# Counters, wait points and matmul order of a GRU recurrence regrouped, on one core

### What is the reference?

```python
def gru(x_seq, W_ih, W_hh, b_ih, b_hh):          # x_seq: 1250 x 512
    H = W_hh.shape[1]                            # 512
    pre_i = x_seq @ W_ih.T + b_ih
    def step(h, pi):
        ph = h @ W_hh.T + b_hh
        r = jax.nn.sigmoid(pi[:H] + ph[:H])
        z = jax.nn.sigmoid(pi[H:2 * H] + ph[H:2 * H])
        n = jnp.tanh(pi[2 * H:] + r * ph[2 * H:])
        h_new = (1.0 - z) * n + z * h
        return (h_new, h_new)
    ...
...
h = jax.nn.relu(gcn_conv(x, edge_index, W1, b1, N))
h = jax.nn.relu(gcn_conv(h, edge_index, W2, b2, N))
h = gru(h, W_ih, W_hh, b_ih, b_hh)
return h @ W_fc + b_fc
```

### Which lines change?

Outside the GRU, one counter of the planning stage is replaced by four named ones, with the same waits. In the GRU, the five counters of the input columns become two: one for half 0, raised once when its last column (n) is in, and one for half 1, raised three times a step. The counters of the high and low part of each half become one, raised twice a step, so that the values waited for are 2t and 3t plus constants. On TensorE, half 0's first product now waits for all columns of half 0; of the n products of half 1 four instead of two come before half 1's new state is needed; and the high products of gate z with half 1's state move from in front of the low wait to behind the r products. On VectorE, half 1's f32 update now comes before its high part. On GpSimd the order of two waits changes.

```diff
--- before.py
+++ after.py
@@ -309,8 +309,8 @@
                 for u in range(2):
                     t = 2 * i + u
                     for c in range(2):
+                        pool.wait_ge(s(f"gru_state{c}"), 2 * t + 3)
                         pool.wait_ge(s(f"gru_upd{c}"), t + 1)
-                        pool.wait_ge(s(f"gru_high{c}"), t + 2)
                         new, start = (a.rearrange("p (j a) -> p j a", a=4) for a in (upd[:, 1 - u, c], upd_add[:, c]))
                         pool.tensor_tensor(start[:, :, 1:3], new[:, :, 2:3].broadcast_to([P, 2, 2]), signs[:].rearrange("p (j a) -> p j a", a=2), ALU.mult).then_inc(s(f"gru_fresh{c}"), 1)
                         pool.tensor_copy(r1[:, 2 * c:2 * c + 2, bass.ds(t, 1)], upd[:, 1 - u, c, 2:8:4]).then_inc(s(f"gru_kept{c}"), 1)
@@ -499,36 +499,34 @@
             with pe.Fori(0, N // 2) as i:
                 for u in range(2):
                     t = 2 * i + u
-                    pe.wait_ge(s("gru_high0"), t + 1)
-                    pe.wait_ge(s("gru_put_r0"), t + 1)
-                    gru_gate(u, 0, 0, 0, part=1)
-                    pe.wait_ge(s("gru_put_nz0"), t + 1)
-                    gru_gate(u, 0, 0, 2, part=1)
-                    gru_gate(u, 0, 0, 1, part=1)
-                    pe.wait_ge(s("gru_low0"), t + 1)
+                    pe.wait_ge(s("gru_state0"), 2 * t + 1)
+                    pe.wait_ge(s("gru_put0"), t + 1)
+                    for g in range(3):
+                        gru_gate(u, 0, 0, g, part=1)
+                    pe.wait_ge(s("gru_state0"), 2 * t + 2)
                     for g in range(3):
                         gru_gate(u, 0, 0, g, part=0)
-                    pe.wait_ge(s("gru_put_r1"), t + 1)
+                    pe.wait_ge(s("gru_put1"), 3 * t + 1)
                     gru_gate(u, 1, 0, 0)
-                    pe.wait_ge(s("gru_put_n1"), t + 1)
-                    gru_gate(u, 1, 0, 2, every[:1])
-                    pe.wait_ge(s("gru_high1"), t + 1)
-                    for g in range(3):
+                    pe.wait_ge(s("gru_put1"), 3 * t + 2)
+                    gru_gate(u, 1, 0, 2, every[:2])
+                    pe.wait_ge(s("gru_state1"), 2 * t + 1)
+                    for g in (0, 2):
                         gru_gate(u, 0, 1, g, part=1)
-                    pe.wait_ge(s("gru_low1"), t + 1)
-                    for g in range(3):
-                        gru_gate(u, 0, 1, g, part=0).then_inc(s(f"gru_{'rzn'[g]}_mm0"), 1)
+                    pe.wait_ge(s("gru_state1"), 2 * t + 2)
+                    gru_gate(u, 0, 1, 0, part=0).then_inc(s("gru_r_mm0"), 1)
+                    gru_gate(u, 0, 1, 1).then_inc(s("gru_z_mm0"), 1)
+                    gru_gate(u, 0, 1, 2, part=0).then_inc(s("gru_n_mm0"), 1)
                     gru_gate(u, 1, 1, 0).then_inc(s("gru_r_mm1"), 1)
-                    gru_gate(u, 1, 0, 2, every[1:])
+                    gru_gate(u, 1, 0, 2, every[2:])
                     gru_gate(u, 1, 1, 2).then_inc(s("gru_n_mm1"), 1)
-                    pe.wait_ge(s("gru_put_z1"), t + 1)
+                    pe.wait_ge(s("gru_put1"), 3 * t + 3)
                     gru_gate(u, 1, 0, 1)
                     gru_gate(u, 1, 1, 1).then_inc(s("gru_z_mm1"), 1)
             for c in range(2):
                 pe.wait_ge(s(f"gru_kept{c}"), N + 2)
-            for columns in ("r0", "nz0", "r1", "n1", "z1"):
-                pe.wait_ge(s(f"gru_put_{columns}"), N + 1)
+                pe.wait_ge(s(f"gru_put{c}"), (N + 1) * (1, 3)[c])
             pe.wait_ge(s("wfc_in"), 16)
             rows_product("fc", 4, r1, w_fc, before=lambda t: turn("fc", t - 3, 0) if t >= 3 else None)
             for t in range(NT - 3, NT):
@@ -705,11 +703,11 @@
                 columns = psum[:, 4 * c + 2, 3:8:4] if g == 2 else psum[:, 4 * c + g, 2:6:3]
                 return nc.scalar.copy(columns, big[:, bass.ds(t * 12 + c * 6 + 2 * g, 2)])
-            put(0, 0, 0).then_inc(s("gru_put_r0"), 1)
+            put(0, 0, 0)
             put(0, 0, 1)
-            put(0, 0, 2).then_inc(s("gru_put_nz0"), 1)
+            put(0, 0, 2).then_inc(s("gru_put0"), 1)
             for g in (0, 2, 1):
-                put(0, 1, g).then_inc(s(f"gru_put_{'rzn'[g]}1"), 1)
+                put(0, 1, g).then_inc(s("gru_put1"), 1)
             with act.Fori(0, N // 2) as i:
                 for u in range(2):
                     t = 2 * i + u
@@ -729,16 +727,16 @@
                     gate_r(0)
                     gate_z(0)
-                    put(t + 1, 0, 0).then_inc(s("gru_put_r0"), 1)
+                    put(t + 1, 0, 0)
                     gate_n(0)
                     gate_r(1)
                     put(t + 1, 0, 1)
-                    put(t + 1, 0, 2).then_inc(s("gru_put_nz0"), 1)
-                    put(t + 1, 1, 0).then_inc(s("gru_put_r1"), 1)
+                    put(t + 1, 0, 2).then_inc(s("gru_put0"), 1)
+                    put(t + 1, 1, 0).then_inc(s("gru_put1"), 1)
                     gate_n(1)
                     gate_z(1)
-                    put(t + 1, 1, 2).then_inc(s("gru_put_n1"), 1)
-                    put(t + 1, 1, 1).then_inc(s("gru_put_z1"), 1)
+                    put(t + 1, 1, 2).then_inc(s("gru_put1"), 1)
+                    put(t + 1, 1, 1).then_inc(s("gru_put1"), 1)
             take_turned("fc", 0)
             take_cols("l1agg", 0, r1, None)
             for f in range(KT):
@@ -989,8 +987,7 @@
                 link(v.tensor_copy(psum[:, 4 * c + 2, 2:8:4], bhhc[:, 8 + 2 * c:10 + 2 * c]))
             dve.sem_inc(s("gru_init"), 1)
             for c in range(2):
-                dve.sem_inc(s(f"gru_high{c}"), 1)
-                dve.sem_inc(s(f"gru_low{c}"), 1)
+                dve.sem_inc(s(f"gru_state{c}"), 2)
                 dve.sem_inc(s(f"gru_fresh{c}"), 1)
             def scan_rz(t, c, g):
@@ -1010,22 +1007,21 @@
                 dve.wait_ge(s(f"gru_fresh{c}"), t + 1)
             def high_part(u, c):
-                v.tensor_tensor_scan(h16[:, 1 - u, c, 0:16:2], upd_mul[:, c], upd_add[:, c], 0.0, ALU.mult, ALU.add).then_inc(s(f"gru_high{c}"), 1)
+                v.tensor_tensor_scan(h16[:, 1 - u, c, 0:16:2], upd_mul[:, c], upd_add[:, c], 0.0, ALU.mult, ALU.add).then_inc(s(f"gru_state{c}"), 1)
             def update(t, u, c):
                 dve.wait_ge(s(f"gru_kept{c}"), t + 1)
                 v.tensor_tensor_scan(upd[:, 1 - u, c], upd_mul[:, c], upd_add[:, c], 0.0, ALU.mult, ALU.add).then_inc(s(f"gru_upd{c}"), 1)
-            def low_part(t, made, u, c):
-
-                dve.wait_ge(s(f"gru_upd{c}"), t + 1)
-                dve.wait_ge(s(f"gru_high{c}"), made)
-                v.tensor_tensor(h16[:, 1 - u, c, 7:16:8], upd[:, 1 - u, c, 3:8:4], h16[:, 1 - u, c, 6:16:8], ALU.subtract).then_inc(s(f"gru_low{c}"), 1)
+            def low_part(t, u, c):
+
+                for last in ("upd", "state") if c == 0 else ("state", "upd"):
+                    dve.wait_ge(s(f"gru_{last}{c}"), t + 1 if last == "upd" else 2 * t + 3)
+                v.tensor_tensor(h16[:, 1 - u, c, 7:16:8], upd[:, 1 - u, c, 3:8:4], h16[:, 1 - u, c, 6:16:8], ALU.subtract).then_inc(s(f"gru_state{c}"), 1)
             with dve.Fori(0, N // 2) as i:
                 for u in range(2):
                     t = 2 * i + u
-                    made = nc.vector.compute_val(t + 2)
                     scan_rz(t, 0, 0)
                     scan_rz(t, 0, 1)
                     scan_n(t, 0)
@@ -1033,13 +1029,13 @@
                     arrived(t, 0)
                     high_part(u, 0)
                     update(t, u, 0)
-                    low_part(t, made, u, 0)
+                    low_part(t, u, 0)
                     scan_n(t, 1)
                     scan_rz(t, 1, 1)
                     arrived(t, 1)
+                    update(t, u, 1)
                     high_part(u, 1)
-                    update(t, u, 1)
-                    low_part(t, made, u, 1)
+                    low_part(t, u, 1)
             for t in range(NT):
                 dve.wait_ge(s("fc_done"), t + 1)
...
```

More of the change, by code:

```diff
@@ L245, in _ @@
             sp.dma_start(*w_rows(wslot(1), io["l1_W2"])).then_inc(s("l1w2_in"), 16)
-            for columns in ("r0", "nz0", "r1", "n1", "z1"):
-                sp.wait_ge(s(f"gru_put_{columns}"), N + 1)
+            for c in range(2):
+                sp.wait_ge(s(f"gru_put{c}"), (N + 1) * (1, 3)[c])
             sp.dma_start(l1_bias, io["l1_b1"].partition_broadcast(P)).then_inc(s("l1b1_in"), 16)
@@ L377, in _ @@
             pe.wait_ge(s("const"), 9)
-            pe.wait_ge(s("plan"), 1)
+            pe.wait_ge(s("edges_f"), 1)
             for a in range(3):
@@ L382, in _ @@
                     m = nc.tensor.transpose(psum[0:EP, a, h * EH:(h + 1) * EH], e_stage[0:EH, a, h], ident[0:EH, 0:EH])
-            m.then_inc(s("plan_turned"), 1)
-            pe.wait_ge(s("plan"), 2)
+            m.then_inc(s("edges_turn"), 1)
+            pe.wait_ge(s("limits"), 1)
             for a in range(2):
@@ L388, in _ @@
```

(22 more changed lines are left out.)

### What did one profiled run look like?

How to read it: one execution, slowest core, us unless ns; L and a number is a source line. 1 busy time by engine, 2 the same in 40 slices (tenths; PEclk the granted TensorE clock), 3 DMA queues, 4 the chain that set the end, 5 groups by cost and what they waited for, 6 DMA issues and landing times.

```text
span 5118.2 us, 335141 instructions
## 1 busy us (share of the span) xinstructions
PE 4987.3 (97%) x131794; PEld 4266.7 (83%) x131795; DVE 2744.1 (54%) x16350; ACT 1883.3 (37%) x15372; POOL 848.0 (17%) x5071
## 2 busy tenths in 40 slices
PE   7899999999999999999999999999999999999989
PEld 7765579999999999999999999999999545555554
DVE  6651345555555555555555555555555535445551
ACT  0110025555555555555555555555555101221110
POOL 0000012222222222222222222222222000000000
PEclk9999999999999999999999999999999998999989
DMA  1012200000000000000000000000000100011011
GB/s 61 0 75 78 92 31 0 0 0 0 0 0 0 0 0 0 0 0 0 0 0 0 0 0 0 0 0 0 0 0 0 58 17 19 17 36 36 19 52 42
DMA packets 28932, 81.11 MB, mean 16 GB/s; under 512 B 1594, under 2 KB 1834, under 8 KB 28858
## 3 DMA queue, kind: packets, MB, share of 16 engines
q1 hardware_dynamic: 28858, 80.03, 4.2%
HBM read 58.08 MB, written 21.95 MB: 16 GB/s over the span
## 4 chain that ended last, share of the span: by engine, by line
PE 94%; DVE 2%; issue 2%; DVEq 1%; ACT 0%; POOL 0%; DMA 0%; ACTq 0%; SPq 0%; POOLq 0%
PE psum L494 64%; PE psum L566 8%; PE psum L363 5%; PE psum L353 4%; PE psum L578 4%; PE psum L411 3%; PE psum L476 2%; PE psum L552 2%; PE psum L642 2%; DVE r L879 1%; PE psum L426 0%; PE psum L458 0%; DVEq L874 0%; DVE r L878 0%; DVE stat L812 0%
## 5 line engine op out<-in xcount | busy, mean ns | idle before, releaser
L494 PE MATMUL psum<-h,r 128*128 128x16 f16 (+1 forms) x80000 | 3033.6, 181 | 8.9 <-ACT psum L706 4.3
L494 PEld LDWEIGHTS psum<-h,r 128*128 128x128 f16 x80000 | 2681.8, 96 | 53.2 <-DVEq L992 4.9
L494 PE MATMUL psum<-h,hn 128*128 128x16 f16 (+1 forms) x40000 | 2180.9, 177 | 0.0
L494 PEld LDWEIGHTS psum<-h,hn 128*128 128x128 f16 x40000 | 1592.9, 96 | 0.0
L998 DVE TENSOR_TENSOR_SCAN psum<-mul_rz,psum 128x6 f32<-128x6 f32 x5000 | 753.4, 167 | 580.6 <-PE psum L494 580.6
L706 ACT COPY psum<-big 128x2 f32 (+1 forms) x7506 | 1003.4, 163 | 0.0
L315 POOL TENSOR_TENSOR upd_add<-upd,signs 128x4 f32<-128x4 f32 x2500 | 505.0, 202 | 2625.0 <-DVE upd L1017 2465.0
L719 ACT ACTIVATE mul_n<-psum 128x2 f32<-128x2 f32 x2500 | 433.8, 174 | 1212.9 <-DVE psum L998 1212.9
L1013 DVE TENSOR_TENSOR_SCAN h<-upd_mul,upd_add 128x8 f16<-128x8 f32 x2500 | 443.8, 178 | 519.4 <-ACT upd_mul L724 300.7
L728 ACT ACTIVATE upd_add<-psum 128x2 f32<-128x2 f32 x2500 | 434.0, 174 | 413.9 <-DVE psum L1004 345.8
L1004 DVE TENSOR_TENSOR_SCAN psum<-mul_n,psum 128x8 f32<-128x8 f32 x2500 | 446.9, 179 | 165.5
(11 more groups left out here) (224 smaller groups left out, 2534.8 us busy)
## 6 DMA issues: line engine op xcount, KB each, us to landing
ws<-in_Wl SPq DMA_DIRECT2D x9, 1024.0 KB, 5.3
ws<-in_Wr SPq DMA_DIRECT2D x9, 1024.0 KB, 7.6
edge_counts<-adj SPq DMA_DIRECT2D x2, 3051.8 KB
edge_weights<-big SPq DMA_DIRECT2D x1, 6103.5 KB
adj_rows<-big SPq DMA_DIRECT2D x1, 6103.5 KB
adj<-adj_rows SPq DMA_DIRECT2D x1, 6103.5 KB
big<-edge_counts SPq DMA_DIRECT2D x1, 6103.5 KB
adj<-edge_weights SPq DMA_DIRECT2D x1, 6103.5 KB
```

The lines of the kernel that those rows point to most:

```text
L494: m = mm(places, whh16[g][:, part, 2 * kc + k, (2 * c + j) * P:(2 * c + j + 1) * P], state.unsqueeze(1).broadcast_to([P, COPIES, 2 - part] ...
```

### How fast was the old version?

| what | before |
|---|---|
| median of 3 runs | 5120.38 us (5113.91 to 5122.88) |
| profiled execution | 5120.38 us, span 5118.2 us |
| mean granted TensorE clock | 0.987 of full speed |
| TensorE matmul / weight load busy | 97% / 83% of the span |
| VectorE, ScalarE, GpSimd busy | 54%, 37%, 17% |
| GRU loop (first to last start of its matmuls) | 695.6 to 3982.1 us |

### What was predicted before the run?

The GRU's step border was taken to bound, state round trip and TensorE's work nearly balanced. 0.053 us less and 0.035 us more give net 0.018 us a step, times 1250: 23 us less, 5098 us, range 5050 to 5180.

### Faster or slower?

Change in run time: +0.94%.

| | before | changed |
|---|---|---|
| median | 5121.63 us (4 runs) | 5167.42 us (5165.75 to 5171.61, 4 runs) |
| ratio | 1 | 1.0094 (95% interval 1.0076 to 1.0111) |
| profiled execution, span | 5118.2 us | 5168.6 us |

The account below looks back on a forecast made before the run.

Parts of the forecast that it names:

- Merging semaphores removes no work of an engine: In the GRU, fewer counters were claimed to take no work off any engine; no time was given to it.
- strongest way to slower: On TensorE's sequencer, register values for multiples of t might add 0.05 us a step: 5160 us; slower in all 0.36.
- The later column: At the step's border, waiting for half 0's n column, ending 0.035 us behind the high half, adds that much.
- Two matmuls less on the round trip: From border to half 0's last reset-gate matmul, 48 matmuls instead of 50: 0.053 us less a step.
- Half 1 just holds: Half 1's high half comes 0.09 us later, at 2001.41, still ahead of its reader at 2001.47; low half not later.

### Why was the prediction wrong?

The prediction was 5098 us, 23 us less; measured were 5167.42 us, 46 us more: inside the stated range, but the other way. It saw where most of the time is decided, at the border of two GRU steps, and missed what the merged counters do there. The table has the gaps in TensorE's stream of loads, beyond its rate of 26.3 ns a load: the mean of a pair of steps (the loop body) between 1000 and 3000 us, from the single load records. A pair comes 625 times.

| kernel | time, us | border with the loop's branch | other border | inside the two steps |
|---|---|---|---|---|
| before | 5121.63 | 0.13 us | 0.08 us | 0 |
| before, with TensorE's new order alone | 5084.89 | 0.12 | 0.02 | 0 |
| before, with TensorE's and VectorE's new orders | 5131.43 | 0.13 | 0.02 | 0.06 |
| changed | 5167.42 | 0.15 | 0.11 | 0.02 |
| changed, r column waited for by itself | 5163.84 | 0.15 | 0.09 | 0.03 |
| the same, TensorE's border values computed ahead of the waits | 5173.94 | 0.16 | 0.02 | 0.10 |
| the same, VectorE's value computed ahead too | 5103.69 | 0.15 | 0.02 | 0 |

- **The main cause.** The waits of the merged counters hold the GRU up in three overlapping places: the first products of a step wait for half 0's n column; a register instruction on TensorE carries the wait for the high half, in front of the first load; and VectorE computes 2t + 3 between the two waits of half 0's low part, which starts 0.38 us behind the high part's start instead of 0.28. With all three undone, and the merged state counters, TensorE's order and VectorE's order kept, the kernel took 5103.69 us: 64 us less than the changed kernel. The first alone undone gave 5163.84 us, the first and second 5173.94 us, and only with the third did the time fall. The table says why: with the border cleared (0.09 to 0.02 us), the late low part, which the border had covered, opened a gap inside the steps (0.03 to 0.10 us). So the three have no separate prices that add up. The third alone undone in the changed kernel was not tried, so whether it would have sufficed is open; the 0.02 us inside the steps there, times 625, make about 12 us, an estimate.
- **"Merging semaphores removes no work of an engine", so no term in the sum: wrong step.** No work was removed, but instructions were added behind waits. The loads resumed 0.14 and 0.17 us behind the high half's end (without and with the branch at the border), in the kernel before 0.05 and 0.08 us. The prediction named extra register values as its strongest way to slower, at 5160 us. That this is close to the result is luck: the 0.05 us a step was assumed, and it stood for their number, not their place. With TensorE's border cleared, the same counters took 70 us less when VectorE's value was computed at the top of the step instead of between the waits (5173.94 to 5103.69 us). What their number may cost shows at the border with the branch alone, 0.15 us against 0.12 to 0.13 us with the counters of before. The Trainium skill's page "Perfetto Trace Analysis" (the section on per-engine timelines) draws a sequencer-only instruction as holding the sequencer during its semaphore wait, while a TensorE or VectorE instruction waits in a queue and the sequencer goes on. The traces agree: at the border without the branch, with the wait on a register instruction the loads resume 0.12 to 0.14 us behind the high half, with it on the first load 0.05 us.
- **The later column, 0.035 us a step: mis-sized.** Added alone to the kernel before, the wait for the n column cost 115 us (5239.16 against 5124.27 us), 0.09 us a step. The column's copy ends only 0.05 us behind the high half, but the loads resumed 0.12 us behind the copy. With the two waits in the other order it took 5185.59 us. In the changed kernel this part of the price is not paid, as the state's wait sits on another instruction: with counters that need only t + 1, and so both waits ahead of the first load again, the changed kernel went up to 5225.05 us.
- **Two matmuls less on the round trip, 0.053 us a step: right mechanism, size wrong.** TensorE's order alone took 5084.89 us, 39 us less than before instead of 66. One of the two borders in the loop body fell from 0.08 to 0.02 us. The other hardly moved when the state came earlier. The prediction read one border and took it for both. At the other the loads start 0.236 us behind the end of the loop's branch on TensorE's sequencer, whether the high half ended 0.08 or 0.14 us ahead of them. That the loop's turn holds this border is read from the traces; no run removed it.
- **"Half 1 just holds": not wrong by the column of numbers it used, but it left out the low part's waits.** With both orders and the counters of before the kernel took 5131.43 us, 46.5 us more than with TensorE's order alone, because the low part of half 1 started 0.11 us behind its high part's end. With the two waits turned round, as the change does it, it started 0.04 us behind.
- **The sum as measured.** TensorE's order -39 us; VectorE's order and the register values computed ahead of the waits, 5103.69 - 5084.89 = +19 us, of which 0.025 x 625 = 16 us lie at the border with the branch (0.122 to 0.147 us); the column and the misplaced values +64 us. Together +44 us, of 46. Each term is the difference of two runs that follow each other, so that they close says nothing by itself; the table is what places them.

### What carries over to other kernels?

In a loop of a few microseconds, a value that a wait compares with should be computed before the wait, not between it and the work that it releases; merging counters so that they need 2t + 1 instead of t + 1 adds such instructions, and the page's busy times do not count them. Where one instruction has two waits, write first the one that comes last, and measure it. When undoing one suspect changes nothing, look in its trace for the next one before dropping it, and read every border of an unrolled body, not one: the loop's branch is at only one of them.

### What did the runs show of the hardware that was not expected?

- With two waits ahead of one instruction, the instruction starts later if the wait written second is the last to be met: on TensorE 0.12 us behind the n column's end against 0.08 us with the waits swapped (5239.16 and 5185.59 us). In the trace the wait written second is an instruction of its own, an EVENT_SEMAPHORE of 51 ns, in front of the load. On VectorE it is 0.11 us against 0.04 us behind the high part's end, in kernels that differ in more than these waits.
- A register value computed between two waits put VectorE's next instruction off by 0.10 us (0.38 instead of 0.28 us), and computed at the top of the step VectorE's value cost nothing visible. On TensorE the register values at the border with the branch still cost when computed ahead of the waits: a gap of 0.15 us against 0.12.
- TensorE's border with the loop's branch (208 ns in the median) kept a gap of 0.12 to 0.13 us in the kernel before and with TensorE's or both new orders in it, with the first load 0.236 us behind the branch's end, whether the state was there 0.08 or 0.14 us ahead of the loads.
